# Layer norm statistics from VectorE's bn_stats and bn_aggr instead of a reduce and ScalarE squares

### What is the reference?

```python
def _layernorm(x, axis=-1, eps=1e-05):
    m = jnp.mean(x, axis=axis, keepdims=True)
    v = jnp.var(x, axis=axis, keepdims=True)
    return (x - m) / jnp.sqrt(v + eps)

x = L0_attn_x
xn = _layernorm(x)                                  # norm n0
s = _L0_attn_ref(xn, ...)                           # linear recurrence
g = _silu(_L0_ffn_ref(xn, ...))                     # top-1 of 8 experts
x = x + s * g
xn = _layernorm(x)                                  # norm n1
s = _L1_attn_ref(xn, ...)                           # causal attention, 16 heads
# _L1_ffn_ref: x1 = xn + layernorm(attention(xn)) * ln1_g + ln1_b     norm n2
#              y  = x1 + layernorm(top-2 of 8 experts(x1)) * ln2_g + ln2_b    norm n3
g = _silu(_L1_ffn_ref(xn, ...))
x = x + s * g
```

### What does the change do?

`begin` takes, tile by tile, a statistics instruction (`bn_stats`, six numbers) and an aggregation (`bn_aggr`, mean and variance) on VectorE. ScalarE no longer squares. In n0, n1 and n2 it takes one root per chunk, that of chunk c+1 ahead of the evacuations of chunk c. In n3 GpSimd adds eps and raises to the power -0.5, behind its shift of the same chunk, and VectorE takes no reciprocal.

```diff
@@ -115,46 +115,53 @@
 
 
 
-    def __init__(self, nc, sem, sb, name):
-        self.nc = nc
-        self.mean_ready, self.std_ready = sem(name + "_mean_ready"), sem(name + "_std_ready")
-        self.summed = sem(name + "_summed")
-        self.sq = sb(name + "_sq", [P, CT, D], F32)
-        self.mean = sb(name + "_mean", [P, TILES], F32)
-        self.var = sb(name + "_var", [P, TILES], F32)
+    def __init__(self, nc, sem, sb, name, powers=False):
+        self.nc, self.powers = nc, powers
+        self.stats_ready, self.rstd_ready = sem(name + "_stats_ready"), sem(name + "_rstd_ready")
+        if powers:
+            self.exponent_ready, self.shifted = sem(name + "_exponent_ready"), sem(name + "_shifted")
+            self.exponent = sb(name + "_exponent", [P, CT], F32)
+        self.parts = sb(name + "_parts", [P, 2, CT, 6], F32)
+        self.stats = sb(name + "_stats", [P, TILES, 2], F32)
         self.std = sb(name + "_std", [P, TILES], F32)
         self.rstd = sb(name + "_rstd", [P, TILES], F32)
 
     def begin(self, link, c, src):
+        for i in range(CT):
+            last = self.nc.vector.bn_stats(self.parts[:, c % 2, i, :], src[:, i, :])
+        link(last)
+        for i in range(CT):
+            last = self.nc.vector.bn_aggr(self.stats[:, c * CT + i, :], self.parts[:, c % 2, i, :])
+        last.then_inc(self.stats_ready, 1)
+
+    def root(self, act, c, eps):
         q = slice(c * CT, (c + 1) * CT)
-        link(self.nc.vector.tensor_reduce(self.mean[:, q], src, AX_X, ALU.add))
-        self.nc.vector.tensor_scalar(self.mean[:, q], self.mean[:, q], -1.0 / D, None, ALU.mult)\
-            .then_inc(self.mean_ready, 1)
-
-    def scalar(self, act, c, src, eps):
+        act.wait_ge(self.stats_ready, c + 1)
+        self.nc.scalar.activation(self.std[:, q], self.stats[:, q, 1], ACT.Sqrt, bias=eps).then_inc(self.rstd_ready, 1)
+
+    def exponents(self, pool):
+        self.nc.gpsimd.memset(self.exponent[:], -0.5).then_inc(self.exponent_ready, 1)
+
+    def power(self, pool, c, eps):
         q = slice(c * CT, (c + 1) * CT)
-        act.wait_ge(self.mean_ready, c + 1)
-        if c:
-            act.wait_ge(self.std_ready, c)
+        pool.wait_ge(self.exponent_ready, 1)
+        pool.wait_ge(self.stats_ready, c + 1)
+        self.nc.gpsimd.tensor_tensor(self.std[:, q], self.stats[:, q, 1], eps.to_broadcast([P, CT]), ALU.add)\
+            .then_inc(self.shifted, 1)
+        pool.wait_ge(self.shifted, c + 1)
+        self.nc.gpsimd.tensor_tensor(self.rstd[:, q], self.std[:, q], self.exponent[:], ALU.pow)\
+            .then_inc(self.rstd_ready, 1)
+
+    def finish(self, link, c, src, out, sem):
+
+        q = slice(c * CT, (c + 1) * CT)
+        link.eng.wait_ge(self.rstd_ready, c + 1)
+        if not self.powers:
+            link(self.nc.vector.reciprocal(self.rstd[:, q], self.std[:, q]))
         for i in range(CT):
             n = c * CT + i
-            last = self.nc.scalar.activation(self.sq[:, i, :], src[:, i, :], ACT.Square, bias=self.mean[:, n:n + 1],
-                                             accum_out=self.var[:, n:n + 1])
-        last.then_inc(self.summed, 1)
-        act.wait_ge(self.summed, c + 1)
-        self.nc.scalar.activation(self.std[:, q], self.var[:, q], ACT.Sqrt, bias=eps, scale=1.0 / D)\
-            .then_inc(self.std_ready, 1)
-
-    def finish(self, link, c, src, out, sem):
-
-        q = slice(c * CT, (c + 1) * CT)
-        link.eng.wait_ge(self.mean_ready, c + 1)
-        link.eng.wait_ge(self.std_ready, c + 1)
-        link(self.nc.vector.reciprocal(self.rstd[:, q], self.std[:, q]))
-        for i in range(CT):
-            n = c * CT + i
-            last = self.nc.vector.tensor_scalar(out[:, i, :], src[:, i, :], self.mean[:, n:n + 1],
-                                                self.rstd[:, n:n + 1], ALU.add, ALU.mult)
+            last = self.nc.vector.tensor_scalar(out[:, i, :], src[:, i, :], self.stats[:, n, 0:1],
+                                                self.rstd[:, n:n + 1], ALU.subtract, ALU.mult)
         last.then_inc(sem, 1)
 
 
@@ -336,8 +343,10 @@
 
             @block.scalar
             def _(act):
+                norm.root(act, 0, t["eps"][:])
                 for c in range(CHUNKS):
-                    norm.scalar(act, c, x[:, c * CT:(c + 1) * CT, :], t["eps"][:])
+                    if c + 1 < CHUNKS:
+                        norm.root(act, c + 1, t["eps"][:])
                     for g in range(4 * c, 4 * c + 4):
                         act.wait_ge(tr_done, g + 1)
                         nc.scalar.activation(xnT[:, g * 512:(g + 1) * 512], ps[:, g % 2, :],
@@ -1412,8 +1423,10 @@
 
             @block.scalar
             def _(act):
+                norm.root(act, 0, t["eps"][:])
                 for c in range(CHUNKS):
-                    norm.scalar(act, c, s[:, c * CT:(c + 1) * CT, :], t["eps"][:])
+                    if c + 1 < CHUNKS:
+                        norm.root(act, c + 1, t["eps"][:])
                     for q in range(4 * c, 4 * c + 4):
                         act.wait_ge(tr_done, q + 1)
                         if q >= 2:
@@ -1880,7 +1893,7 @@
         x, x1 = sb("x_again", [P, TILES, D], F32), sb("x1_again", [P, 2, CT, D], F32)
         y = [sb(f"y_best{a}", [P, TILES, D], F32) for a in range(2)]
         g2, b2 = sb("ln2_g", [P, D], F32), sb("ln2_b", [P, D], F32)
-        norm = Norm(nc, sem, sb, "n3")
+        norm = Norm(nc, sem, sb, "n3", powers=True)
         w_in, x_in, x1_in = sem("w_in"), [sem(f"x_in{c}") for c in range(CHUNKS)], [sem("x1_in0"), sem("x1_in1")]
         got = [sem(f"got{c}") for c in range(CHUNKS)]
         inner, gated, done, out_done = sem("inner"), sem("gated"), sem("done"), sem("out_done")
@@ -1919,6 +1932,7 @@
 
             @block.gpsimd
             def _(pool):
+                norm.exponents(pool)
                 pool.wait_ge(w_in, 32)
                 part = lambda a, c: a[:, c * CT:(c + 1) * CT, :]
 
@@ -1932,6 +1946,7 @@
                     pool.wait_ge(x1_in[c % 2], 16 * (c // 2 + 1))
                     nc.gpsimd.tensor_tensor(x1[:, c % 2, :, :], x1[:, c % 2, :, :], over(b2[:], CT, 1), ALU.add)\
                         .then_inc(shifted_x1, 1)
+                    norm.power(pool, c, t["eps"][:])
                     if c >= 2:
                         last_sum(c - 2)
                 last_sum(CHUNKS - 2)
@@ -1939,10 +1954,7 @@
             @block.scalar
             def _(act):
                 part = lambda c: y[0][:, c * CT:(c + 1) * CT, :]
-                norm.scalar(act, 0, part(0), t["eps"][:])
                 for c in range(CHUNKS):
-                    if c + 1 < CHUNKS:
-                        norm.scalar(act, c + 1, part(c + 1), t["eps"][:])
                     act.wait_ge(inner, c + 1)
                     nc.scalar.activation(part(c), part(c), ACT.Silu).then_inc(gated, 1)
 
```

### What does the profiler show before the change?

One profiled execution on the slowest core, in us unless ns is written; L12 is line 12 of the kernel. 1 busy time (PEld: TensorE's weight loads), 2 busy tenths in 40 slices (PEclk: granted clock), 3 DMA queues, 4 the chain that ended last, 5 costly groups with the idle time before them and its releaser, 6 DMA issues. The chain is left out here.

```text
span 2753.9 us, 60218 instructions
## 1 busy us (share of the span) xinstructions
PE 2191.8 (80%) x19568; PEld 1691.0 (61%) x19568; DVE 1774.3 (64%) x3990; ACT 1352.2 (49%) x4273; POOL 1083.2 (39%) x1317
## 2 busy tenths in 40 slices
PE   2748922399999999236999999999999999899910
PEld 2428921045555554225888888888888887799910
DVE  3426754457777774557777777777777776566658
ACT  3203334056666666323555555555555555455533
POOL 1274651212222220214666666633333333455623
PEclk8878965579999999668999999999999999999965
DMA  7617734435555551210000000000000000677774
GB/s 163 130 51 220 243 102 131 45 38 57 56 55 56 55 56 16 72 31 19 22 20 22 19 19 20 19 6 4 4 4 4 4 2 2 195 225 223 226 208 128
DMA packets 196486, 204.54 MB, mean 74 GB/s; under 512 B 18225, under 2 KB 160689, under 8 KB 196273
## 3 DMA queue, kind: packets, MB, share of 16 engines
q1 hardware_dynamic: 183088, 176.00, 29.3%
q0 software_dynamic: 13312, 27.49, 2.8%
HBM read 118.33 MB, written 59.15 MB: 64 GB/s over the span
## 5 line engine op out<-in xcount | busy, mean ns | idle before, releaser
L1616 POOL TENSOR_TENSOR a_prob<-a_prob,a_rec 128x256 f32<-128x256 f32 (+1 forms) x512 | 411.2, 821 | 515.7 <-DVE a_rec L1724 515.7
L1651 ACT ACTIVATE a_prob<-a_ps_s,a_nmax 128x128 f32<-128x128 f32 (+1 forms) x1024 | 416.6, 423 | 230.7 <-DVE a_nmax L1712 230.7
L1129 DVE TENSOR_REDUCE f_nmax<-f_ps_s 128x2 f32<-128x512 f32 x512 | 338.8, 689 | 130.6 <-PE f_ps_s L1203 126.3
L1055 ACT ACTIVATE f_prob<-f_ps_t 128x512 f32<-128x512 f32 x512 | 299.6, 602 | 204.4 <-PE f_ps_t L1212 199.1
L1791 PE MATMUL a_ps_s<-a_kT,a_qT 64*128 64x128 f32 (+1 forms) x2048 | 280.2, 371 | 0.0
L597 POOL DMA_INDIRECT scratch_outs<-y,places x224 | 229.3, 1023 | 86.6 <-issue 83.6
L1712 DVE TENSOR_REDUCE a_nmax<-a_ps_s 128x2 f32<-128x256 f32 (+1 forms) x512 | 260.1, 550 | 3.2 <-PE a_ps_s L1797 2.4
L1203 PE MATMUL f_ps_s<-f_ks,f_qs 65*128 65x256 bf16 x1024 | 208.2, 287 | 29.4 <-DVE f_nmax L1129 17.9
L626 ACT ACTIVATE w_hi<-w 128x512 fp32r<-128x512 f32 x112 | 70.7, 631 | 314.0 <-DMA w<-in_w 313.5
L1808 PE MATMUL a_ps_t<-ident,a_prob 128*128 128x128 f32 x1536 | 221.0, 280 | 3.4 <-ACT a_probT L1660 2.0
L1212 PE MATMUL f_ps_t<-f_qs,f_ks 68*128 68x256 bf16 x1024 | 202.5, 280 | 22.8 <-DMA f_qs<-f_mT 17.8
(11 more groups left out here) (235 smaller groups left out, 4957.0 us busy)
## 6 DMA issues: line engine op xcount, KB each, us to landing
w<-in_w SPq DMA_DIRECT2D x112, 578.0 KB, 4.3
scratch_rows<-pad SPq DMA_DIRECT2D x28, 520.0 KB
xr<-scratch_rows SPq DMA_DIRECT2D x112, 130.0 KB, 2.3
f_qs<-f_parts SPq DMA_DIRECT2D x192, 64.0 KB
f_ks<-f_parts SPq DMA_DIRECT2D x192, 64.0 KB
scratch_xnT<-xnT_b SPq DMA_DIRECT2D x16, 256.0 KB, 2.0
scratch_x_rows<-x SPq DMA_DIRECT2D x4, 1024.0 KB, 5.5
f_slab<-scratch_xnT SPq DMA_DIRECT2D x32, 128.0 KB, 2.1
```

What stands on the lines that cost most here:

```text
L1055: nc.scalar.activation(prob[g % 2][:, k, :], ps_t[h % 2][:], ACT.Exp).then_inc(exp_done, 1)
L1129: nc.vector.tensor_reduce(nmax[j % 2][:, :, h], ps_s[h % 2][:].rearrange("p (r k) -> p r k", r=2), AX_X, ALU.max, negate=True).then_inc(ma ...
L1616: last = nc.gpsimd.tensor_tensor(cols, cols, over(rec[p % 2][:, q, :], (q + 1) * P, 2), ALU.mult)
L1651: last = nc.scalar.activation(prob[p % 4][:, h, cols], ps_s[p % 2][:, h, cols], ACT.Exp, bias=nmax[p % 2][:, q, h:h + 1], accum_out=sums[p ...
```

### What were the times without the change?

| what | us |
|---|---|
| median of the runs | 2753.52 |
| the profiled execution's own time / its span | 2755.66 / 2753.9 |
| busy: PE / DVE / ACT / POOL | 2191.8 / 1774.3 / 1352.2 / 1083.2 |
| norm n0: first reduce to last scaled tile | 11.65 to 89.1 |
| norm n1: first addition to last scaled tile | 385.9 to 455.3 |
| norm n2: first reduce to last scaled tile | 1109.8 to 1202.2 |
| norm n3: first addition to last addition (out store follows) | 2651.6 to 2746.8 |
| VectorE's idle time before the reciprocal (L153): n0 | 4.41 + 15.74 + 7.79 + 10.54 = 38.5 |
| the same: n1 | 1.43 + 6.04 + 6.22 + 10.79 = 24.5 |
| the same: n2 | 3.92 + 10.99 + 8.35 + 10.24 = 33.5 |
| the same: n3 | none |

### What was expected?

The prediction took VectorE's 96.5 us of idle time before the reciprocals, waiting for ScalarE's squares and root, as the limit where the change acts. Terms of -21 (n2), -9 (n1), -3 (n0) and +4 (n3) gave -29 us: 2724 us, range 2708 to 2744.

### Did it help?

Change in run time: -1.5%.

The changed kernel takes 2711.31 us, the median of four runs (2702.7 to 2720.85). Its time is 0.9845 of the time before, 95% interval 0.9812 to 0.9878: about 43 us or 1.5% faster. (Two of the four executions of the kernel before that were taken beside it, at 2790 and 2792 us, count as slow and do not enter the ratio, though they lift that set's median to 2771.95.) The forecast was 2724 us within 2708 to 2744, and "within 2%".

What follows compares the result with a forecast made beforehand.

Steps and rivals of the forecast that it cites:

- A statistics instruction costs as much as a scaled tile (0.26 us) and an aggregation 0.1 us, so 3.5 us more per chunk and 14 per norm: VectorE's new work in each norm: a chunk costs 5.9 us where the reduce and the mean cost 2.4.
- n1 gives 9 us: Second norm: 24.5 us of waits less 14 us of new work is 10.5, less about 1.5 for GpSimd's products.
- 1.5 us for which GpSimd's products were to hold the second chunk back: Second norm: a deduction of about 1.5 us from the 10.5 us saved, leaving 9 us.
- n2 gives 21 us: Third norm: 33.5 us of waits less 14 us of new work is 19.5, about 21 with the logits closing up.
- The 1.5 us for logits that come closer together: Third norm: less waiting lets the four chunks' logits close up, raising the saving from 19.5 to about 21 us.
- n0 is capped at 3 us by the padding: First norm: routing would gain over 20 us, but the scatter also needs the padding, capping the gain at about 3 us.
- n3 loses 4 us, and the power on GpSimd is off the path: Last norm: 14 us of work come in, three mean scalings and four reciprocals go; 4 us lost, GpSimd's power costing nothing.
- A statistics instruction might be slowed by GpSimd, which would turn the result (0.55 us a tile, 2768 us): All norms, slower case: statistics plus aggregation at about 0.55 us a tile, by fixed cost or GpSimd contention, makes 2768 us.

### Why was the prediction right in direction and range, and which of its terms were mis-sized?

The main cause of the gain is that ScalarE's squares left the chain in the second and third norms (n1 and n2). VectorE stood before each chunk's reciprocal until ScalarE had squared 16 tiles one by one and taken the root; these waits were 24.5 us in n1 and 33.5 in n2. With nothing changed but those squares left out (the root taken of a constant), the two blocks together were 41.6 us shorter; with the full change they are 44.7 us shorter (94.5 to 75.9 and 154.7 to 128.6). The other part of the edit, ScalarE's root ahead of its copies of the tiles out of PSUM, is the smaller one: with the root put back behind those copies, n1's block took 2.3 us more and n2's 7.1.

The prediction named this mechanism, the way and the class of the result. The median of 2711 us lay 3 us inside the lower edge of its range, as the gains of n1 and n2 were put too low.

- *A statistics instruction costs as much as a scaled tile (0.26 us) and an aggregation 0.1 us, so 3.5 us more per chunk and 14 per norm.* Mis-sized, and this is the main step that failed. Sixteen statistics and sixteen aggregations take 3.2 + 1.1 us (0.20 and 0.07 each), 1.9 us more per chunk than the reduce and the mean, 7.6 us per norm. (The step also rounded up: the difference of 0.28 and 0.19 us that it took for an aggregation is 0.09, which makes 1.4 us for sixteen and not 1.7.) The scaled tile was taken as a price because it reads a tile of the same shape; it was about a third too dear, and no run here shows why.
- *n1 gives 9 us.* It gave 18.6. Some 6.4 us of the difference are the price above. A term was missing: before, the scaling of the mean took 2.0 us instead of 0.17 in each of the first two chunks, behind GpSimd's products, and these stalls went with it (3.7 us). Another, 1.5 us for which GpSimd's products were to hold the second chunk back, did not occur: VectorE's second addition started together with GpSimd's last product and took 2.26 us as alone. It hung on the price, too: with every statistics instruction issued twice, that addition took 3.53 us. Against these, 2.5 us were lost, mostly in the stores at the end of the block.
- *n2 gives 21 us.* It gave 26.1 (23.5 to 27.4 by other pairs of executions). The step counted all four waits, 33.5 us, and the new work of all four chunks. But the first stretch, up to the end of the first scaled tiles, ends with GpSimd's four additions whatever VectorE does: it took 20.5 us before, 20.2 after, 20.2 with the squares left out and 20.5 with the statistics doubled. So the first wait of 3.9 us gave nothing and two chunks' work cost nothing; the other three waits are 29.6 us, less two chunks' work 3.8, which makes 25.8. The wrong price was therefore worth 3.2 us here and not 6.4. With every statistics instruction issued twice, 12.4 us more work for VectorE, n2's block grew by 5.0 us and n1's by 13.8. The 1.5 us for logits that come closer together did not show: VectorE's waits for them inside the norm fell by 0.6 us, and the way from the last scaled tile to the end of the routing grew by 0.9.
- *n0 is capped at 3 us by the padding.* The mechanism was right, the size was 0: the scatter started at 121.2 us against 121.1. The last padding piece was given 4 us to land; the scatter came 8.6 us after it was started in both kernels (112.49 to 121.10 and 112.63 to 121.20). With 18 of the 28 pieces moved out of the way, the changed kernel's scatter started at 85.9 us and its time fell to 0.9765 of the kernel before (0.9709 to 0.9822); the same move on the kernel before changed nothing (1.0033, 0.9996 to 1.007).
- *n3 loses 4 us, and the power on GpSimd is off the path.* It lost 2.6, which is near the forecast by luck, as errors stood against each other. The statistics were 6.4 us cheaper. But the power was on the path: it takes 2.9 us for 16 numbers per partition, and in the third chunk, whose shift comes late, VectorE waited 3.21 us for it. In the first chunk the time saved went to a longer wait for the next chunk's rows (4.07 us for the DMA, before 2.58), and its scaled tiles took 5.45 us beside GpSimd, before 4.19.
- *A statistics instruction might be slowed by GpSimd, which would turn the result (0.55 us a tile, 2768 us).* It is not: beside GpSimd's additions sixteen took 3.16 us, and 3.18 without. (That sum also left out, for n3, the stalls of the mean's scaling and the reciprocals, about 10 us, that the main sum took off.) The operations that do stand behind GpSimd are those that stood before, the scaled tiles (11.37 and 12.54 us for 4.19 us of work) and the mean's scaling (up to 3.55 us for 0.17). The Trainium skill, "GPSIMD Engine Reference", section "1. Specifications", says that GpSimd shares its SBUF interfaces with VectorE, with contention for VectorE instructions that run in a two-port mode or have two SBUF inputs. The trace agrees for an instruction with two SBUF inputs: n1's first addition took 6.58 us beside GpSimd's product, and 2.28 alone. In which mode the scaled tiles run it does not show; it shows that they are held, and that the statistics, like the reduce before them (2.27 us beside the same additions), are not.

The sum of the steps was -29 us; the measured one is 43 by the ratio and 42.5 by the blocks. In the profiled executions the terms above account for each block to within 1 us, which is closer than they can be trusted, as n2's block differs by up to 2.6 us between two executions of the same code.

### What carries over to other kernels?

When two engines take turns, add up the idle time of the one on the path before the hand-over, then subtract what it takes on: here 58 us of waits stood against 15 us of new work in two norms, and the blocks gave 44.7. That the difference comes so close hides terms that cancelled. Where a third engine sets the length of a stretch, as GpSimd's 16.5 us of additions did at the start of n2, neither the waits nor the new work inside it count. Look for the next holder before counting a gain: in n0 33 us vanished behind padding that was about as late as the routing, and only the run with both out of the way showed them. And an operation moved to an idle engine still has to be ready when it is asked for: 2.9 us of power on GpSimd came onto the path in the one chunk whose input was late.

### What did the runs show of the hardware?

A power on GpSimd costs 2.9 to 3.0 us for 128 x 16 elements, where its addition of the same shape takes 0.22.

GpSimd and VectorE hold each other up both ways, a whole instruction at a time. In n1 of the changed kernel GpSimd's first product of 128 x 2048 elements, with VectorE idle, took 4.50 us. VectorE's first addition was started 0.07 us after the second product, ended 2.15 us after it and took 6.58 us instead of 2.28. The last product was started together with VectorE's second addition, and there it was GpSimd that took longer, 6.64 us, while the addition took 2.26.

The untouched `small_attention` took between 629.5 and 680.5 us in eight profiled executions, in step with TensorE's mean granted clock in that stretch, as a share of its full speed: 0.92 at 629.5 and 633.9, 0.91 at 636.3, 0.90 at 641.1 to 644.3, 0.88 at 650.2, 0.84 at 680.5. From the windows view (length, busy time of PE, weight loads, VectorE, ScalarE and GpSimd, then granted clock, DMA share and GB/s), first the kernel before:

```profile
467.00:1103.30 636.30, 554.74 (x4864) 305.91 (x4864) 418.88 (x814) 359.44 (x708) 138.90 (x197) 0.91 0.44 49
```

then the run with only n1 and n2 changed:

```profile
443.80:1124.30 680.50, 597.58 (x4864) 326.14 (x4864) 420.12 (x814) 360.89 (x709) 138.82 (x197) 0.84 0.41 45
```

The other engines do the same work in the same time (VectorE 418.9 and 420.1 us); only TensorE's matmuls are longer (554.7 and 597.6). What lowers the clock in one execution and not in another was not tried. The edits do not explain it by what they show here: the two kernels with only n1 and n2 changed, which differ in the place of the root alone, had 0.84 and 0.90.
